# Every chunk of the graph hops gathered by the pool engine, and step numbers taken ready-made from a table

**Trace summary.** How to read it: one execution, slowest core, us unless ns; L and a number is a source line. 1 busy time by engine, 2 the same in 40 slices (tenths; PEclk the granted TensorE clock), 3 DMA queues, 4 the chain that set the end, 5 groups by cost and what they waited for, 6 DMA issues and landing times.

```text
span 7590.1 us, 111277 instructions
## 1 busy us (share of the span) xinstructions
PE 4157.4 (55%) x14998; PEld 2668.5 (35%) x14998; DVE 3678.2 (48%) x12174; ACT 2125.3 (28%) x7038; POOL 4133.9 (54%) x4261
## 2 busy tenths in 40 slices
PE   7544444464444444644444445667776646777673
PEld 6322222242222222422222223444444434444442
DVE  6443433353333333433333334566666736666667
ACT  4000000020000000200000003667777647777673
POOL 6664545445555454455454543566666456666664
PEclk7676666686666666866666667777777767777776
DMA  3332222222222222222222224233333233333333
GB/s 94 90 91 72 80 68 78 68 75 74 72 73 76 69 79 68 89 75 79 69 79 69 77 66 129 79 88 89 89 90 88 83 90 89 89 89 90 89 88 119
DMA packets 317599, 627.34 MB, mean 83 GB/s; under 512 B 90142, under 2 KB 189185, under 8 KB 316896
## 3 DMA queue, kind: packets, MB, share of 16 engines
q0 software_dynamic: 191488, 526.25, 24.9%
q1 hardware_dynamic: 111376, 88.64, 3.7%
q10 hardware_dynamic: 14064, 5.34, 0.3%
HBM read 573.37 MB, written 47.33 MB: 82 GB/s over the span
## 4 chain that ended last, share of the span: by engine, by line
ACTq 30%; issue 28%; PE 14%; ACT 10%; DVE 8%; another core or an unknown queue 7%; POOL 2%; DVEq 1%; DMA 1%; SPq 0%; POOLq 0%
ACTq L833 26%; PE main L1233 6%; ACT ring L965 4%; ACTq L829 4%; DVE acc L1431 3%; ACT oh L943 3%; PE main L1043 2%; PE pso L1149 2%; POOL ring L723 2%; ACT ohT_room L931 1%; PE main L1126 1%; ACT oh L951 1%; DVE ring L1285 1%; DVEq L1431 1%
## 5 line engine op out<-in xcount | busy, mean ns | idle before, releaser
L1431 DVE TENSOR_TENSOR acc<-acc,main 128x264 f32 (+2 forms) x4160 | 1765.3, 424 | 3292.6 <-issue 1398.9
L691 POOL DMA_INDIRECT ring<-conv_tab,csrc x2316 | 2196.0, 948 | 1988.4 <-PE main L1126 1230.1
L1126 PE MATMUL main<-ring,oh 128*128 x4992 | 1942.2, 534 | 2360.4 <-issue 1115.4
L1126 PEld LDWEIGHTS main<-ring,oh 128*128 128x128 f32 x4992 | 1173.5, 261 | 3126.2 <-issue 2956.9
L703 POOL DMA_INDIRECT ring<-attn_tab,sidx x1664 | 1594.3, 958 | 1165.9 <-issue 419.0
L1233 PE MATMUL main<-ring,oh 128*128 128x264 f32 x3328 | 1372.0, 526 | 310.2 <-ACT ring L965 160.8
L965 ACT ACTIVATE ring<-ring 128x64 f32<-128x64 f32 x3328 | 907.5, 340 | 0.0
L1233 PEld LDWEIGHTS main<-ring,oh 128*128 128x128 f32 x3328 | 668.2, 245 | 502.2 <-issue 298.0
L1423 DVE TENSOR_SCALAR oh<-iota,dloc 128x128 f32<-128x128 f32 x2505 | 755.6, 302 | 89.3 <-issue 66.2
L943 ACT ACTIVATE oh<-iota,dloc 128x128 f32<-128x128 f32 x1664 | 527.5, 392 | 5.2 <-DMA attn_tab<-oh 5.2
L1759 DVE TENSOR_TENSOR ring<-ring 128x128 f32<-128x128 f32 x1664 | 466.6, 286 | 0.0
(11 more groups left out here) (217 smaller groups left out, 2838.4 us busy)
## 6 DMA issues: line engine op xcount, KB each, us to landing
ring<-conv_tab ACTq DMA_DIRECT2D x3840, 1.0 KB
ring<-conv_tab,csrc POOLq DMA_INDIRECT x2316
ring<-attn_tab,sidx POOLq DMA_INDIRECT x1664
conv_tab<-oh SPq DMA_DIRECT2D x14, 896.0 KB, 4.1
ring<-attn_tab SPq DMA_DIRECT2D x14, 896.0 KB, 8.0
flag_room<-start_rows SPq DMA_DIRECT2D x416, 8.0 KB
flag_room<-end_rows SPq DMA_DIRECT2D x416, 8.0 KB
attn_tab<-ring SPq DMA_DIRECT2D x7, 910.0 KB, 4.3
```

Of the source, the lines that this page charges most:

```text
L691: pool.indirect_dma_start(ring3[:, c % U, 0:C], None, conv_tab[k], bass.IndirectOffsetOnAxis(ap=csrc[:, c:c + 1], axis=0)).then_inc(gather ...
L1126: nc.tensor.matmul(main[s % 4][:, 0:width], oh[:, (s % OHR) * P:(s % OHR + 1) * P], ring[:, bass.ds(at, width)], start=True, stop=True).th ...
L1431: nc.vector.tensor_tensor(a, a, main[k][:, 0:width], ALU.add).then_inc(added, 1)
```

**Old kernel.**

| what | value |
|---|---|
| measured, median of 3 | 7629.34 us (7619.0 to 7632.68) |
| the profiled execution: its time, its span | 7592.31 us, 7590.1 us |
| busy: PE, DVE, ACT, POOL | 4157.4, 3678.2, 2125.3, 4133.9 us |
| chain that ended last, largest shares | ACTq L833 26%, "issue" 28% |
| indirect gathers of the hops, L691 | 2316, mean 948 ns |
| row fetches of the hops, L833 | 3840 DMAs of 1.0 KB |
| register instructions in VectorE's queue at the sums, L1431 | 7176 ALU_OP (3/45/1397 ns), 4056 FUSED_REGOPS (3/57/1397 ns) |
| loads of packed words into TensorE's registers, L1116 | 312, 3/590/809 ns |

**Reference program.**

```python
h = relu(layernorm(x)); out_norm, in_norm = clip(out_deg,1)**-.5, clip(in_deg,1)**-.5
for i in range(3):
    h = h * out_norm[:, None]
    h = segment_sum(h[src], dst, N) * in_norm[:, None]
    h = h @ W[i] + b[i]
    if i < 2: h = relu(h)
x = x + h
h = relu(layernorm(x))
for W, a_src, a_dst, b in the two layers:          # 4 heads of 64, self loops added to the edges
    g = (h @ W).reshape(N, 4, 64)
    al = leaky_relu((g*a_src).sum(-1)[src] + (g*a_dst).sum(-1)[dst], 0.2)
    e = exp(al - segment_max(al, dst)[dst])
    h = segment_sum((e / segment_sum(e, dst)[dst])[..., None] * g[src], dst) + b   # relu between
out = x + h
```

**Modification.** The row fetches of ScalarE and all that served them (their source numbers `arow`, the counts `free_at`, the waits of `landed`) are gone; GpSimd gathers all 782 chunks of every hop. The packed words are replaced by a table `step_tab` of four whole numbers a step: the count of `arrived[k]` to wait for, the column of the slot, the column of the tile's sums and the column of the tile's logits. It is computed on VectorE, turned by one transpose, written to HBM and read back. TensorE now loads two sets of eight numbers per eight steps of a hop, VectorE one set of eight; in the attention layers each loads sixteen per group of sixteen steps where it loaded four words.

```diff
-T_ROOT = EARLY + 3
+T_ROOT = EARLY
 ...
+            return nc.values_load_multi_w_load_instructions(
+                step_tab[row:row + 1, s:s + n], engines=[engine], min_val=1 if row == ARRIVALS else 0, max_val=LAST_AT[row],
 ...
             def landed(k, c):
-                if by_act(k, c):
-                    sp.wait_ge(*act_rows(k, c // AS - 1 - A_FIRST[k]))
-                else:
-                    sp.wait_ge(gathered[c % U], 16 * pool_gathers(k, c))
-                sp.sem_inc(arrived, 1)
+                sp.wait_ge(gathered[c % U], 16 * pool_gathers(k, c))
+                sp.sem_inc(arrived[k], 1)
 ...
                 for c in range(0, EC):
-
-                    if by_act(k, c):
-                        continue
                     pool.wait_ge(products_done, CR + k * S + max(c - U + LAG + 1, 0))
 ...
-            hop_rows(0)        # and hop_rows(1), hop_rows(2): ScalarE's row fetches
 ...
-                        words = nc.values_load_multi_w_load_instructions(
-                            cwords[0:1, s:s + 8], engines=[mybir.EngineType.PE], min_val=0, max_val=(1 << 25) - 1,
+                        counts = step_values(mybir.EngineType.PE, ARRIVALS, s, 8)
+                        slots = step_values(mybir.EngineType.PE, SLOT_AT, s, 8)
 ...
-                    pe.wait_ge(arrived, (words[s % 8] & 1023) + (k * EC + 1))
+                    pe.wait_ge(arrived[k], counts[s % 8])
 ...
-                                     ring[:, bass.ds(at, width)], start=True, stop=True).then_inc(products_done, 1)
+                                     ring[:, bass.ds(slots[s % 8], width)], start=True, stop=True).then_inc(products_done, 1)
 ...
-                    t = tile_number((pk[q] >> (6 * k)) & 63)
-                                          tvb[:, bass.ds(t * LW, LW)], start=True, stop=True)
+                                          tvb[:, bass.ds(tiles[j], LW)], start=True, stop=True)
 ...
             def accumulate(at, k, width, s):
-                a = acc[:, bass.ds(t * AW, width)]
+                a = acc[:, bass.ds(at, width)]
 ...
-                    t = tile_number((pk >> (6 * (s % 4))) & 63)
-                    accumulate(t, s % 4, C + 1 if k == 0 else C, k * S + s)
+                    accumulate(sums_at[s % 8], s % 4, C + 1 if k == 0 else C, k * S + s)
```

More of the change, by code:

```diff
@@ L72 @@
 CR = 32
-AS = 65
-NA = EC // AS - 1
-A_FIRST = (3, 0, 0)
 assert LOW * HIGH == NT * P and LP * LC == E and LC % (2 * HB) == 0 and NT % TB == 0 and S % 8 == 0 and U > LAG + 1 and S >= EC + NT - 1
@@ L98, in gnn @@
         end_any = dram("end_any", (1, SX))
-        tile_of = dram("tile_of", (1, SX))
-        chunk_of = dram("chunk_of", (1, SX), I32)
+        step_words = dram("step_words", (4, SX), I32)
         conv_tab = [dram(f"conv_tab{k}", (NT * P, C)) for k in range(HOPS)]
@@ L112, in gnn @@
         endt = sb("endt", [P, SX])
-        tpk = sb("tpk", [1, SX // 4], I32)
         iota = sb("iota", [P, P])
@@ L137, in gnn @@
         ad = sb("ad", [P, 2 * G * LW])
[L138 to L142, removed]
+        flag_room = sb("flag_room", [P, 2 * GB * P])
+        sfl, efl = flag_room[0:H * G, 0:GB * P], flag_room[0:H * G, GB * P:2 * GB * P]
+        step_tab = flag_room[H * G:H * G + 4, 0:SX].bitcast(I32)
         rsf = sb("rsf", [1, GB * H * G])
@@ L236, in gnn @@
         tsc = ring[:, o_c + 4 * SB:o_c + 5 * SB]
-        cword = ring[:, o_c + 5 * SB:o_c + 6 * SB].bitcast(I32)
         cslot = ring[:, o_c + 6 * SB:o_c + 7 * SB].bitcast(I32)
@@ L241, in gnn @@
         o_c += 8 * SB + P + 2
[L242 to L245, removed]
         assert o_c <= RING * AW
@@ L258, in gnn @@
         cmpo = endt[:, 0:SB * NT].rearrange("p (b t) -> p b t", t=NT)
[L259 to L262, removed]
+        step_rowsT = oh[0:4 * SB, o_k + 3 * SX:o_k + 3 * SX + P].bitcast(I32)
+        step_cols = oh[:, o_k + 3 * SX + P:o_k + 3 * SX + P + 4 * SB]
+        crowf = oh[:, o_k + 3 * SX + P + 4 * SB:o_k + 3 * SX + P + 4 * SB + KB * P]
+        o_k += 3 * SX + P + 4 * SB + KB * P
         t128 = oh[:, o_k:o_k + SB]
@@ L300, in gnn @@
         flags_out = sem("flags_out")
-        tiles_out = sem("tiles_out")
-        tiles_in = sem("tiles_in")
+        words_T = sem("words_T")
         steps_ready = sem("steps_ready")
@@ L315, in gnn @@
         gathered = [sem(f"gathered{j}") for j in range(U)]
-        arrived = sem("arrived")
+        arrived = [sem(f"arrived{k}") for k in range(HOPS)]
         chunk_rows_in = sem("chunk_rows_in")
@@ L361, in gnn, with step_values @@
         self_ready = sem("self_ready")
-        nself = sem("nself")
-        def tile_number(value):
-            return nc.s_assert_within(value, 0, NT - 1, skip_runtime_bounds_check_because="clamped on the chip before it is packed")
+        nself = arrived[HOPS - 1]
+        ARRIVALS, SLOT_AT, SUMS_AT, LOGITS_OF = range(4)
+        LAST_AT = (EC, (U - 1) * AW, (NT - 1) * AW, (NT - 1) * LW)
+        def step_values(engine, row, s, n):
+            return nc.values_load_multi_w_load_instructions(
+                step_tab[row:row + 1, s:s + n], engines=[engine], min_val=1 if row == ARRIVALS else 0, max_val=LAST_AT[row],
+                skip_runtime_bounds_check_because="chunk, slot and tile are clamped on the chip")[1]
         ONES_COL = C
@@ L385, in staged_rows @@
             return room[:, at:at + width]
-        def by_act(k, c):
-            return c % AS == 0 and A_FIRST[k] < c // AS <= NA
         def pool_gathers(k, c):
[L393 to L400, removed]
+            return k * len(range(c % U, EC, U)) + c // U + 1
         def past(engine, semaphore, n):
@@ L449, in _ @@
             chunk_rows(b3(csrc), src, chunk_rows_in)
[L450 to L461, removed]
+            sp.wait_ge(words_ready, 2)
+            sp.dma_start(step_words.rearrange("w (b p) -> (w b) p", p=P), step_rowsT).then_inc(words_in, 16)
+            sp.wait_ge(words_in, 16)
+            sp.dma_start(step_tab, step_words).then_inc(words_in, 16)
             for q in range(NI):
@@ L643, in _ @@
                                 allow_small_or_imprecise_dtypes=True))
-            link(nc.gpsimd.iota(older, pattern=[[AS, NA]], base=AS - U, channel_multiplier=0,
-                                allow_small_or_imprecise_dtypes=True))
             link(nc.gpsimd.iota(sid, pattern=[[P, SB]], base=0, channel_multiplier=1,
@@ L715, in _ @@
                 gather_attn(l)
-                pool.wait_ge(nself, l + 1)
+                pool.wait_ge(nself, EC + l + 1)
                 for i in range(0, NI):
@@ L808, in _ @@
                 act.wait_ge(flags_out, 64)
[L810 to L834, removed]
             def nb_free(m, t):
@@ L876, in rectify_scaled @@
                 nc.scalar.activation(nb_of(t), sums_of(t), ACT.Relu, scale=inorm[:, t:t + 1]).then_inc(nb_ready, 1)
-            hop_rows(1)
             act.wait_ge(added, 4 + 2 * S)
@@ L892, in rectify_centred @@
                                      ).then_inc(nb_ready, 1)
-            hop_rows(2)
             rectify_centred(0)
@@ L1082, in _ @@
                                      ).then_inc(counts_sum, 1)
+                if i == 6:
+                    pe.wait_ge(words_ready, 1)
+                    nc.tensor.transpose(psb[0:4 * SB, P:2 * P], step_cols, ident[:, :]).then_inc(words_T, 1)
                 for _ in range(T_EARLY.get(i, 0)):
@@ L1092, in _ @@
                     chunk_turn(n)
-                if n == KB + SB:
-                    pe.wait_ge(words_ready, 3)
-                    nc.tensor.matmul(psb[0:1, 0:NA], ones[:, 0:1], before, start=True, stop=True).then_inc(counts_sum, 1)
             assert NT - 1 - t > KB + SB
@@ L1115, in conv @@
                     if s % 8 == 0:
-                        words = nc.values_load_multi_w_load_instructions(
-                            cwords[0:1, s:s + 8], engines=[mybir.EngineType.PE], min_val=0, max_val=(1 << 25) - 1,
-                            skip_runtime_bounds_check_because="slot and chunk are clamped on the chip before they are packed")[1]
+                        counts = step_values(mybir.EngineType.PE, ARRIVALS, s, 8)
+                        slots = step_values(mybir.EngineType.PE, SLOT_AT, s, 8)
                     pe.wait_ge(onehots, oh_base(k) + s + 1)
                     pe.wait_ge(added, k * S + s + 1)
-                    pe.wait_ge(arrived, (words[s % 8] & 1023) + (k * EC + 1))
+                    pe.wait_ge(arrived[k], counts[s % 8])
                     pe.nop(nofuse=True)
-                    at = nc.s_assert_within(words[s % 8] >> 10, 0, (U - 1) * AW, skip_runtime_bounds_check_because="clamped on the chip before it is packed")
                     width = C + 1 if k == 0 else C
                     nc.tensor.matmul(main[s % 4][:, 0:width], oh[:, (s % OHR) * P:(s % OHR + 1) * P],
-                                     ring[:, bass.ds(at, width)], start=True, stop=True).then_inc(products_done, 1)
```

(69 more changed lines are left out.)

**Effect.** New time over old: 0.8991, so faster.

The changed kernel takes 6860.0 us (median of 4 runs, 6850.15 to 6868.34) against 7624.17 us for the kernel before beside it: a ratio of 0.8991, interval 0.8981 to 0.9001. The time lies inside the forecast range of 6400 to 6920 us, 170 us above the 6690 us forecast.

The account below looks back on a forecast made before the run. The prediction took the hops to be bound by the arrival of chunks, held up by ScalarE's row fetches. 7629 us less 860 (hops) and 75 (attention layers) gave 6694 us, predicted as 6690 us, range 6400 to 6920 us.

Parts of the forecast that it names:

- The main cause: Hops: bound by the arrival of chunks, TensorE waiting 796.1 us for SyncE's count, with 26% of the span on ScalarE's row fetches.
- The pace without the rows: Hops without row fetches: 1.54 us per gather, three hops 3612 us against 4217 us, 605 us saved.
- The table's part in the hops: Hops: ready-made numbers remove most decoding by VectorE and TensorE between steps, bringing some 1.43 us per chunk, 860 us saved altogether.
- Gathers counted as the whole hop: Hops: each taken as 782 chunks at the pace per gather, 3355 us for three at 1.43 us.
- Which decoding mattered: Steps: VectorE's register decoding (up to 1397 ns) and TensorE's both stand in the long issue gaps between steps.
- The attention layers: Attention layers: may gain 3% of about 2500 us, 75 us.
- The preparation: Preparation: changes by under 10 us.
- The slower outcome that was feared: Hops: doubled register loads and a never-pausing GpSimd slow every step, hops 4500 us, about 7900 us in all; chance of slower 0.02.

**Why the prediction was right in its direction and range, and where its sizes missed.**

**The main cause.** ScalarE's queue was the clock of the hops. For every 65 chunks it issued one chunk as 128 one-row DMAs, 0.95 us from one to the next and 125 us a turn, back to back; TensorE then waited 796.1 us for chunks to be counted in. With those 30 chunks gathered by GpSimd instead, and nothing else changed, the kernel took 7020.3 us where the kernel before took 7599.1 us: 579 us, about three quarters of the gain. The prediction had this cause right. It did not say why a row took that long: half of them took 0.39 us, and the mean came from instructions of ScalarE's queue that were held for 0.7 to 1.4 us, mostly while GpSimd gathered.

**The pace without the rows, right.** It was forecast from a stretch of the kernel before that had no row fetches, 1.54 us per gather, for a saving of 605 us. Measured with the rows alone gone: 1.52 us per gather, and 579 us. That the 30 chunks moved to GpSimd would cost little was right as well: 30 gathers at 1.25 us are 38 us of its time, within the waits that it still had.

**The table's part in the hops, right in kind and too large.** The forecast put the ready-made numbers at 255 us in the hops, by a pace of 1.43 us per gather. It was measured on one chip by two kernels without the row fetches, one with the packed words and one with the table and one register operation of TensorE more per step: the hops fell from 3682 to 3527 us, 155 us, the pace from 1.52 to 1.46 us, and the whole time by 207 us (7020.3 to 6813.3 us). The term was mis-sized by 100 us. In the hops of the changed kernel itself the pace was 1.47 us. The 1.43 us was an estimate between 1.25 and 1.54 us and came from no row.

**Gathers counted as the whole hop, a slip that partly cancelled.** The forecast took a hop for 782 gathers at the pace, 3355 us for three. In the changed kernel 782 gathers at 1.47 us make 1150 us, but a hop took 1182 us from first to last product, and the three 3546 us. The hops before were read too short as well, 4217 us for 4260 us. So 714 us came off the hops by the traces, where 860 us were forecast. The errors add up to the miss of 170 us: 146 us too much for the hops and 72 us too much for the attention layers, less 12 us of earlier start and the 36 us by which the medians lie further apart than the two profiled spans.

**Which decoding mattered, half shown.** The prediction named both engines. One of the two register operations that the change took out of each step of TensorE was put back and cost nothing (6813 us, ratio 0.8966 against 0.8991); the other was not tried. Two added to each step of VectorE cost a ratio of 0.0168, 128 us to within some 26 us. VectorE's unpacking stood between the wait for a product and its sum, and its instructions could be held for up to 1.4 us; with ready-made columns the one that remains takes 46 ns each time. In the two profiled executions on one chip the table saved 189 us: 155 us in the hops, 20 us in the attention layers and 11 us by the earlier start.

**The attention layers, missed.** 75 us were forecast, 3% of their time. The layers took 2534 us before and 2531 us after. Of the two kernels without row fetches on one chip, the one with the packed words took 2523 us and the one with the table 2503 us. The gain was that small although VectorE's register operations in the steps of a layer fell from about 2330 to 880 records. Few of the queue instructions were held there in the first place (36 of over 0.65 us in the first layer's steps before, some 430 per hop), and with the table there were 70. That there was little to win back is a likely reason and was not tested.

**The preparation, off by little.** Under 10 us was forecast, and the first product starts 12 us earlier.

**The slower outcome that was feared.** TensorE's loads of table numbers did double, from 103 to 206 recorded in a hop and from 56 to 116 us of its queue's time. Nothing came of it: the kernel was 10% faster, and one more register operation in each step of TensorE cost nothing either.

**What stays open.** A gather still starts every 1.47 us where GpSimd alone needs 1.25 us. It isn't bytes: gathering half of every row left the time as it was (6803 us against 6813 us, 44 GB/s instead of 87). It isn't arithmetic: 160 us less of it in a hop on TensorE and VectorE each, by products and sums of 64 columns, left the hop at 1190 us. It isn't how far GpSimd may run ahead either, which grows from 15 to 63 chunks through a hop by the wait's form: the pace was 1.43 to 1.51 us in every tenth of a hop. The hand-over between engines in the slow spells, or the number of rows a gather has, remain; neither was tried alone. The trace speaks for the hand-over: in the changed kernel TensorE waited 844.3 us for VectorE's one-hot matrices and only 85.4 us for chunks to be counted in.

The Trainium skill, "DMA: Bandwidth & Descriptors", section "Issuing engines are not separate DMA queues", says that issuing DMAs from several engines saves only the time it takes to initiate them, usually small beside the transfers. Here that time was not small: 120.5 us for a chunk on ScalarE's queue, where GpSimd issued one in 1.25 us.

**What to carry to other kernels.**

A side engine that takes a share of a stream becomes the clock of the whole stream once its share takes longer than the rest: check that its queue has gaps, and compare its turn (here 125 us for one chunk) with the stream's own time for the same stretch (65 x 1.5 us = 98 us). Register work of an engine is worth taking out where it stands between another engine's result and the reply to it; one such operation per step on TensorE, which waited anyway, cost nothing here. Time an issuing queue beside the engines it will run with: a row took 0.48 us while GpSimd stood idle and 1.11 us otherwise. The pace after a bottleneck is removed can be read from a stretch where it wasn't active yet.

**What the hardware showed that was not expected.**

- Queue instructions of 20 to 60 ns in the median (a semaphore wait, a register operation), and the issue of a row DMA (235 ns), lasted up to 1.4 us in the hops, on TensorE, VectorE and ScalarE. It goes with GpSimd's gathering: in the three hops of the kernel before, 53 of the 3770 queue instructions of these engines in GpSimd's idle stretches (over 5 us long, from 2 us after a gather) lasted over 0.65 us, and 4321 of the other 31236. VectorE's register operation was spared entirely where it was the only one per sum (46/46/46 ns); with two more, VectorE's queue was held over 400 times per hop. What holds them wasn't found.
- One engine's held instructions can double (256 to 493 in a hop on TensorE) with no change of the time.
- Halving the bytes of all indirect gathers of a hop changed its time by 0.3% (1182 to 1179 us).
- With products of 64 columns instead of 256 the granted clock of a hop was 0.50, the 1.2 GHz level, and no longer 0.69, with TensorE busy for 463 us of 1190 us instead of 628 us of 1182 us; a matmul's median went only from 478 to 421 ns.
